# Causal attention on one core: three score banks, a shared bank for sums and folds, maxima turned on VectorE, products in two halves

### What does this kernel compute?

```python
q = q * cos + _rotate_half(q) * sin          # k likewise; per head [4096, 32]
scores = jnp.einsum('bhqd,bhkd->bhqk', q, k) / norm
scores = jnp.where(causal, scores, mask_value)
attn = jax.nn.softmax(scores, axis=-1)
out = jnp.einsum('bhqk,bhkd->bhqd', attn, v)
...
x = x + attention(xn) + ffn(xn)              # all in float32
```

### What does the change do?

One of eight PSUM banks is regrouped: `misc` goes, folds and turned folds move into the bank `sums`, and score blocks get a third bank. `add_exps` therefore waits until the folds before it are read, and `fold_group` until the sums before it are copied. The quadrants summed by TensorE are chosen anew (10 in a head, as before). The products of a quadrant are entered in two halves of 256 query columns, after the second and the fourth pair of blocks; the first half of each group is opened by a zeroing matmul. VectorE turns the maxima with a 32 by 32 block transpose, the store writes whole rows of 128 bytes, and two loads bring them back. Loads of a head's q, k, v and y and the stores of its output are issued by ScalarE, one in a step, instead of SyncE.

```diff
-    BANKS = 2
+    BANKS = 3
-    BY_PE = {0: (0,), 3: (2,), 4: (2,), 5: (2, 4), 6: (2, 4), 7: (2, 4, 6)}
+    BY_PE = {0: (0,), 4: (3,), 5: (3, 4), 6: (3, 4, 5), 7: (4, 5, 6)}
+    LOAD_AT, STORE_AT = 2, 6
+    ROWS_IN = MROWS * DMA
...
-        misc = ps("misc", [P, G], F32)
-        num, den = misc[:, 0:P], misc[:, P:2 * P]
-        turned = misc[:, 2 * P:].rearrange("p (k n) -> p k n", k=2)
+        num, den = sums[:, 0:P], sums[:, P:2 * P]
+        turned = sums[:, 2 * P:].rearrange("p (k n) -> p k n", k=2)
...
             def rows(k, b, g, landed):
                 sp.wait_ge(mx_read, k + 1)
-                sp.dma_start(S["nm"][g % 2].rearrange("r (t p) -> p r t", p=P),
-                             nm[g % 2][:, :, :].bitcast(F32),
-                             allow_slow_non_contiguous=True).then_inc(nm_stored[g % 2], DMA)
+                sp.dma_start(S["nm"][g % 2], nmt[g % 2][:, :]).then_inc(nm_stored[g % 2], DMA)
                 sp.wait_ge(nm_stored[g % 2], landed)
-                sp.dma_start(qst[b][ROWS:ROWS + MROWS, g * G:(g + 1) * G].bitcast(F32),
-                             S["nm"][g % 2]).then_inc(rows_landed[g % 2], DMA)
+                parts = S["nm"][g % 2].rearrange("(a c) r -> c a r", c=HD)
+                for m in range(MROWS):
+                    row = qst[b][ROWS + m:ROWS + m + 1, g * G:(g + 1) * G].bitcast(F32)
+                    sp.dma_start(row.rearrange("o (t a r) -> o t a r", t=TPG, r=HD),
+                                 parts[m * TPG:(m + 1) * TPG].unsqueeze(0)).then_inc(rows_landed[g % 2], DMA)
...
-            def per_quadrant(bank, r, quad, weights, first):
+            def per_quadrant(bank, r, quad, weights, first, cols=range(G)):
                 g, q = quad
-                if first and g == 0:
+                if first and cols.start == 0 and (g == 0 or cols.stop < G):
                     pe.matmul(bank[:, :], K["zeros"][:, 0:P], K["zeros"][:, :], start=True, stop=False,
                               skip_group_check=True)
                 for j in range(TPG):
-                    w = width(quad, j)
-                    last = pe.matmul(bank[j * HD:(j + 1) * HD, w], weights(j), probs(r, quad, j),
-                                     start=(first and g > 0), stop=(q == g), skip_group_check=True)
+                    at = width(quad, j).start
+                    lo = max(at, cols.start)
+                    if lo < cols.stop:
+                        last = pe.matmul(bank[j * HD:(j + 1) * HD, lo:cols.stop], weights(j),
+                                         probs(r, quad, j)[:, lo - at:cols.stop - at],
+                                         start=(first and g > 0 and len(cols) == G), stop=(q == g and cols.stop == G), skip_group_check=True)
...
             def add_exps(i, r, b, quad):
                     pe.wait_ge(sums_copied, nth(summed_groups, i, b, g) + 1)
+                    if not isinstance(i, int) or i > 0 or folds_before(r + 1) > 1:
+                        pe.wait_ge(fold_read, 2 * NG * i + folds_before(r + 1))
...
-            def values(i, n, r, b, quad, gg):
+            def values(i, n, r, b, quad, gg, half):
                 g, q = quad
-                pe.wait_ge(p_ready, TPG * (n + 1))
-                if not by_pool[r % QUADS]:
+                if half == 0:
+                    pe.wait_ge(p_ready, TPG * (n + 1))
+                    if q == 0:
+                        pe.wait_ge(o_copied, gg + 1)
+                elif not by_pool[r % QUADS]:
                     add_exps(i, r, b, quad)
-                if q == 0:
-                    pe.wait_ge(o_copied, gg + 1)
-                last = per_quadrant(pv, r, quad, lambda j: vh[b][:, TPG * q + j, :], q == 0)
-                last.then_inc(pv_done, 1)
+                last = per_quadrant(pv, r, quad, lambda j: vh[b][:, TPG * q + j, :], q == 0,
+                                    range(half * G // 2, (half + 1) * G // 2))
+                if half == 1:
+                    last.then_inc(pv_done, 1)
...
             def fold_group(i, b, gg, g, copied):
                 pe.wait_ge(fold_read, gg + 1)
+                pe.wait_ge(sums_copied, 1 + copied)
...
             def steps(i, first, last):       # TensorE, in the loop over the four pairs j of blocks
-                    if n in turn_at and not (first and turn_at[n][0] < 0):
-                        h, g = turn_at[n]
-                        turn_group(group0 + h * NG + g)
-                    ...values after the loop
+                        if j == TPG - 1 and n in turn_at and not (first and turn_at[n][0] < 0):
+                            h, g = turn_at[n]
+                            turn_group(group0 + h * NG + g)
+                        if j % 2:
+                            late_values(i, n, first, j // 2)
...
         def _(act):                          # ScalarE; transfers() is called at the head of each step
+            def transfers(i, n, first, last):
+                if LOAD_AT <= n < LOAD_AT + 7:
+                    if n == LOAD_AT:
+                        act.wait_ge(pv_done, STEPS * i + RING)
+                    load(1, 2 * i + 1, n - LOAD_AT)
+                if n == STORE_AT and not first:
+                    act.wait_ge(fold_read, 1 + 2 * NG * i)
+                    act.dma_start(out_v[2 * i - 1], yh[1][:, :, :]).then_inc(out_stored[1], DMA)
+                if n == STORE_AT + 6:
+                    if not first:
+                        act.wait_ge(out_stored[1], DMA * i)
+                    act.dma_start(yh[1][:, :, :], S["y"][2 * i + 1]).then_inc(y_loaded[1], DMA)
...
                 dve.tensor_reduce(bank[:, 0:TPG], parts[:, :, 0:g + 1], axis=AX.X, op=ALU.max, negate=True)
                 own.step(dve.tensor_reduce(hi, parts[:, :, 0:g + 1], axis=AX.X, op=ALU.max, negate=True))
-                dve.tensor_tensor(lo, bank[:, 0:TPG], hi.bitcast(F32), ALU.subtract).then_inc(mx_read, 1)
+                own.step(dve.tensor_tensor(lo, bank[:, 0:TPG], hi.bitcast(F32), ALU.subtract))
+                dve.transpose(nmt[g % 2][:, :], nm[g % 2][:, :].bitcast(F32)).then_inc(mx_read, 1)
```

More of the change, by code:

```diff
@@ L65, in declare @@
         y=dram("y_heads", [HEADS, P, NT, HD], F32),
-        nm=dram("maxima", [2, 2, G], F32),
+        nm=dram("maxima", [2, P, HD], F32),
     )
@@ L833, in attend, with folds_before, sums_before @@
             lt_at[(n + 2) % STEPS] = (n // QUADS if n + 2 < STEPS else -1, g)
+    uses = sorted([(n, "fold") for n in fold_at] + [((n - 1) % STEPS, "sums") for n in lt_at])
+    first_sums = {}
+    for n in range(STEPS):
+        g, q = quads[n % QUADS]
+        if g in BY_PE and q == BY_PE[g][0]:
+            first_sums[n + 1] = (n // QUADS, g)
+    def folds_before(n):
+        return sum(at < n for at in fold_at)
+    def sums_before(n):
+        return sum(use == "sums" and at <= n for at, use in uses)
     assert last_fold[1] == NG - 1 and len(fold_at) == len(closings) == len(copy_at) and max(out_at) < STEPS
-    assert len(lt_at) == 2 * len(BY_PE)
+    assert len(lt_at) == len(first_sums) == 2 * len(BY_PE)
+    for n, (h, g) in first_sums.items():
+        assert not any(at in range(n, n + BY_PE[g][-1] - BY_PE[g][0]) for at in fold_at)
     ctx = ExitStack()
@@ L848, in attend @@
         pmax = [sb(f"pmax{b}", [P, TPG, NG], F32) for b in range(2)]
-        nm = [sb(f"nm{b}", [P, MROWS, TPG], F32R) for b in range(2)]
+        nm = [sb(f"nm{b}", [P, HD], F32R) for b in range(2)]
+        nmt = [sb(f"nmt{b}", [P, HD], F32) for b in range(2)]
         masked = [sb(f"masked{t}", [P, G], F32) for t in range(TPG)]
@@ L899, in _ @@
         def _(sp):
[L900 to L907, removed]
@@ L919, in store @@
[L919 to L924, removed]
-                for n in range(STEPS):
[L926 to L941, removed]
+                parts = S["nm"][g % 2].rearrange("(a c) r -> c a r", c=HD)
@@ new lines, in rows, with steps @@
+                for m in range(MROWS):
+                    row = qst[b][ROWS + m:ROWS + m + 1, g * G:(g + 1) * G].bitcast(F32)
+                    sp.dma_start(row.rearrange("o (t a r) -> o t a r", t=TPG, r=HD),
+                                 parts[m * TPG:(m + 1) * TPG].unsqueeze(0)).then_inc(rows_landed[g % 2], DMA)
+            for c in range(AHEAD):
+                if c in ends:
+                    rows(c, 0, ends[c], DMA * (ends[c] // 2 + 1))
+            def steps(i, last):
+                for n in range(STEPS):
@@ L945, in steps @@
                                  DMA * (NG * i + NG // 2 * h + ends[c] // 2 + 1))
[L947 to L958, removed]
+            with sp.Fori(0, PAIRS - 1) as i:
+                steps(i, False)
+            steps(PAIRS - 1, True)
         @block.tensor
@@ L1009, in add_exps, with fold_group @@
                     last.then_inc(sums_done, 1)
-            def values(i, n, r, b, quad, gg):
+            def values(i, n, r, b, quad, gg, half):
                 g, q = quad
-                pe.wait_ge(p_ready, TPG * (n + 1))
```

(86 more changed lines are left out.)

### What did one profiled run look like?

The page is one execution under the profiler, slowest core; times in us unless marked ns, Lnnn a source line. Parts: engine busy times, 40 slices in busy tenths (PEclk is TensorE's granted clock), DMA queues, the critical chain, the costliest instruction groups (busy, mean ns, idle before and its releaser), DMA issues.

```text
span 3701.8 us, 65371 instructions
## 1 busy us (share of the span) xinstructions
PE 3302.1 (89%) x19316; PEld 1913.4 (52%) x19352; DVE 2208.0 (60%) x4902; ACT 1761.4 (48%) x3479; POOL 1977.8 (53%) x1277
## 2 busy tenths in 40 slices
PE   4767659999999799999988999989989898999998
PEld 3555548888888544444443444444444344444443
DVE  6888853333333366666655666656656566666663
ACT  3444433333333156555544555545555455555555
POOL 3454532222222166765856658657566565765866
PEclk9888879999999789999999999999999999999999
DMA  4746463111111322022120220202202022121100
GB/s 173 233 162 230 165 257 112 46 45 45 45 45 45 80 47 47 7 53 41 13 54 2 53 42 13 53 11 45 53 2 54 2 53 42 13 53 28 27 7 7
DMA packets 378991, 231.82 MB, mean 63 GB/s; under 512 B 336928, under 2 KB 336928, under 8 KB 367776
## 3 DMA queue, kind: packets, MB, share of 16 engines
q1 hardware_dynamic: 378656, 227.84, 24.0%
HBM read 139.20 MB, written 88.60 MB: 62 GB/s over the span
## 4 chain that ended last, share of the span: by engine, by line
PE 44%; DMA 7%; ACT 6%; POOL 4%; issue 3%; another core or an unknown queue 1%; DVE 1%; ACTq 0%; POOLq 0%; SPq 0%; DVEq 0%
PE st L981 16%; PE pv L997 12%; PE mx L972 8%; ACT p L1107 5%; DMA maxima<-nm 4%; PE sums L997 3%; POOL acc L1234 3%; DMA qst<-maxima 2%; PE misc L1039 2%; POOL acc L1250 1%; PE st L984 1%; PE misc L1047 1%; DMA vh<-v_heads 0%; DVE pmax L1167 0%
## 5 line engine op out<-in xcount | busy, mean ns | idle before, releaser
L1107 ACT ACTIVATE p<-st 128x512 f32<-128x512 f32 (+3 forms) x2304 | 1191.8, 567 | 1143.1 <-PE st L981 772.9
L1167 DVE TENSOR_REDUCE pmax<-mx 128x1 f32<-128x512 f32 x1792 | 1166.6, 686 | 676.7 <-PE mx L972 625.2
L981 PE MATMUL st<-qst,kst 98*128 98x512 f32 (+3 forms) x2304 | 1016.9, 443 | 160.9 <-ACT p L1107 71.0
L1234 POOL TENSOR_TENSOR acc<-acc,p 128x1024 f32<-128x1024 f32 x384 | 911.6, 2374 | 272.0 <-ACT p L1107 225.6
L972 PE MATMUL mx<-kst,qst 96*128 96x512 f32 (+3 forms) x2304 | 927.8, 409 | 35.9 <-DMA vh<-v_heads 23.3
L981 PEld LDWEIGHTS st<-qst,kst 98*128 98x128 f32 x2304 | 440.5, 191 | 894.6 <-ACT p L1107 607.8
L997 PE MATMUL pv<-p,vh 128*32 128x512 f32 (+3 forms) x4608 | 624.2, 580 | 0.1
L1234 POOL TENSOR_TENSOR acc<-p 128x1024 f32<-128x1024 f32 x112 | 266.3, 2378 | 427.1 <-PE misc L1039 299.8
L972 PEld LDWEIGHTS mx<-kst,qst 96*128 96x128 f32 x2304 | 458.5, 199 | 69.2 <-issue 23.7
L1250 POOL TENSOR_TENSOR acc<-acc,p 128x512 f32<-128x512 f32 x448 | 387.8, 866 | 171.2 <-ACT p L1107 110.8
L671 PE MATMUL gu<-m_x_hi,wt 128*128 128x512 f32 x1024 | 399.8, 390 | 24.5 <-DMA wt<-w_ternary 24.5
(11 more groups left out here) (116 smaller groups left out, 3333.2 us busy)
## 6 DMA issues: line engine op xcount, KB each, us to landing
qst<-qk_split SPq DMA_DIRECT2D x48, 512.0 KB
kst<-qk_split SPq DMA_DIRECT2D x48, 512.0 KB
qk_split<-e_hi SPq DMA_DIRECT2D x64, 256.0 KB, 2.0
qk_split<-e_lo SPq DMA_DIRECT2D x64, 256.0 KB, 2.2
wq<-w_mlp SPq DMA_DIRECT2D x9, 1536.0 KB, 9.5
w_ternary<-wqo SPq DMA_DIRECT2D x8, 1536.0 KB, 6.4
wt<-w_ternary SPq DMA_DIRECT2D x7, 1536.0 KB, 22.0
xg<-x SPq DMA_DIRECT2D x9, 1024.0 KB, 11.8
```

Of the source, the lines that this page charges most:

```text
L981: last = pe.matmul(bank[:, w], kst[b][0:ROWS + MROWS, kb * P:(kb + 1) * P], qst[b][0:ROWS + MROWS, g * G + w.start:(g + 1) * G], start=Tru ...
L1107: act.activation(probs(r, quad, j), st[(TPG * r + j) % BANKS][:, w], ACT.Exp, scale=SCALE).then_inc(p_ready, 1)
L1167: dve.reduce_max(parts[:, t, kc:kc + 1], bank[:, 0:w], axis=AX.X).then_inc(mx_read, 1)
L1234: own.step(pool.tensor_tensor(out, a, b, ALU.add))
```

### How fast was the old version?

| what | value |
|---|---|
| time, median of 3 runs | 3696.85 us (3682.61 to 3699.0) |
| profiled execution: own time / span | 3703.61 / 3701.8 us |
| busy share TensorE / VectorE / ScalarE / GpSimd | 89% / 60% / 48% / 53% |
| busy TensorE in 1600 to 2000 us (attention) | 370.73 of 400 us, granted clock 0.97 |
| score matmuls, L981 | 2304, 443 ns mean |
| exponentials, L1107 | 2304, 567 ns mean |
| row maxima, L1167 | 1792, 686 ns mean |

### Faster or slower?

The edit cost 2.4% of the run time.

The kernel became slower: 3782.64 us, median of 4 runs (3763.54 to 3792.52), against 3694.7 us for the kernel before in the same set of runs. The ratio is 1.0237, 95% interval 1.0187 to 1.0287. The forecast was 3580 us.

What follows compares the result with a forecast made beforehand. The prediction took TensorE to set the pace in attention. It summed 3697 - 200 (third bank) - 65 (rows) + 127 (second entries) + 26 (zeroing matmuls) = 3585 and forecast 3580 us, range 3480 to 3670.

Steps and rivals of the forecast that it cites:

- The gain from the third bank: In attention's steps, a third score bank removes TensorE's wait before the third score block: 0.42 us a step, 200 us taken.
- The price of the second entry: Products entered twice a step in attention cost two more starts from a stop, 0.11 us each: 127 us.
- The rows: TensorE's waits for rows of maxima returning by DMA, 75 us in 16 heads; turned maxima were to save 65 us.
- The way to slower: First sums of 80 groups wait for VectorE's fold reads in the shared bank: 216 us, ending at 3796 us; slower 0.08.

### Why was the prediction wrong?

The forecast was 3580 us, a gain of 117 us; the change took 3782.64 us and lost 88 us against the 3694.7 us of the kernel before. The main cause is where the first half of the products stands: in the middle of the step it waits for a copy by ScalarE, which cost 174 us, and it needs an entry of its own into the product's column tiles, which cost 115 us net. With all else of the change kept and both halves moved to the end of the step, the kernel took 3493.57 us. By the runs the change is made of these parts, each the difference of the times of two kernels:

| part | us |
|---|---|
| turned maxima, with loads on ScalarE and another choice of quadrants | -75 |
| third score bank, sums and folds in one bank | -85 |
| halves as such (both at the end of the step) | +10 |
| the first half moved to the middle of the step, copy of the product bank early | +115 |
| the copy after two exponentials, as the change has it | +174 |
| sum | +140 |

The sum counts from 3643.0 us, the time of the kernel before where these parts were measured. In the set of the change itself it took 3694.7 us, which leaves the 88 us; why it took 52 us more there is open.

**The step that failed: a wait was left out.** The sum had no term for the product bank. There is one, and the first product of each group may not start before ScalarE has copied the group before. With the products at the end of the step the copy had four pairs of blocks to hide behind; the first half comes after two, and ScalarE does two exponentials of about 0.55 us before the copy of 0.60 us. The trace of the changed kernel shows TensorE idle for it 127 times, 186 us in all. With the copy moved ahead of the exponentials, the only edit, the waits fell to 17.6 us and the kernel from 3782.64 to 3608.44 us, 174 us. The code of ScalarE's step gave this order beforehand: the diff leaves it as it was.

**The gain from the third bank was sized too high.** The forecast put it at 200 us, from 0.42 us a step, and let it stand beside the price of the halves. Measured, it is 85 us with whole products, and nothing with halves: with two score banks and the separate bank put back the change took 3778.87 us. In a plain step the third bank takes 0.33 us off with whole products, 3.32 to 2.99 us; the halves remove the same wait by themselves and put their own price on, so that the plain step took 3.32 us before the change and 3.33 us after it. With whole products the steps that got shorter gained 146 us over the 16 heads, and others lost 55 us, because score waits were not the limit in every step. Both are worked out from the traces, from the mean distances between the first score block of a quadrant and that of the next over heads 2 to 15; three of the steps show it:

| step (us), with the scores of quadrant | two banks, whole products | three banks, whole products | the same, accumulators in turn, result added earlier |
|---|---|---|---|
| 22 of 36, plain | 3.32 | 2.99 | 2.99 |
| 13, with the fold of group 3 | 4.16 | 5.48 | 3.61 |
| 20, with sums in the shared bank | 4.23 | 5.04 | 4.44 |

The faster TensorE ran into GpSimd, which starts each head late, and into the shared bank. With GpSimd's two accumulators used in turn the kernel gained 42 us more, and with VectorE's result one maximum earlier 20 us more.

**The price of the second entry was right in the total, in part by luck.** It was put at 127 us, two starts of 0.11 us in 576 steps; it measured 115 us, the kernel with only the copy moved ahead (3608.44 us) against the one with both halves at the end of the step (3493.57 us). But a plain step got 0.34 us longer, 2.99 to 3.33 us, not 0.22, and the total stayed near the forecast because other steps lost less or nothing: the one with the fold of group 3 even took 3.95 instead of 4.71 us, since a slower TensorE waits less for GpSimd. The starts show a part of it: 0.33 us on both sides of a product instead of 0.23 to 0.24. The Trainium skill, TensorEngine Tiling (Array Packing), section Key Properties, says that changing the tiling mode drains TensorE. The trace agrees: score blocks use all 128 columns and products four tiles of 32, and halves that stay together leave the plain step at 2.99 us. So the third bank and the halves were two cures of one wait: with the third bank in place the halves only added their price.

**The rows were right.** The forecast was 65 us; the turned maxima alone measured 70 us, and the store takes 1.42 instead of 9.14 us until the loads are issued.

**The way to slower was near in time, by luck, and wrong in cause.** The forecast named the shared bank and 3796 us; the change took 3782.64 us. But TensorE waited for the fold before its sums 44 times and 12.0 us in the whole trace, not 216 us, and with the separate bank put back, at two score banks, the change took 3778.87 us, as much as with the shared one.

### What carries over to other kernels?

When an operation is moved earlier in a loop, list every semaphore that it waits on and where the engine that signals it stands in its own order; a copy that was hidden can become the wait of every group, here 174 us. Do one cure for a wait at a time: splitting an operation to fill another engine's delay cost 0.34 us in a plain step here, and a third bank removed the same delay without that price. When a step gets faster, look at once at the engines with little slack, and feed them earlier rather than give them less.

### What was not expected of the hardware?

Halving the products' columns is nearly free as long as the halves follow each other: 3493.57 us against 3483.54 us with whole products, 0.9598 and 0.9561 of the kernel before with overlapping intervals, although the products then take twice the matmuls. And saving entries into column tiles gained nothing: with the products of two quadrants entered together, 20 entries in a head instead of 36, the kernel took 3491.56 us. In the steps without products the maxima started 0.5 to 0.6 us apart, near VectorE's 0.61 us for a maximum; that this alone ate the gain is argued and not shown.
